# Cover terms as a scaled in-place update on ScalarE, eight pairs' differences on TensorE

**Trace summary.** One profiled execution on the slowest core, in us unless ns is written; L12 is line 12 of the kernel. 1 busy time (PEld: TensorE's weight loads), 2 busy tenths in 40 slices (PEclk: granted clock), 3 DMA queues, 4 the chain that ended last, 5 costly groups with the idle time before them and its releaser, 6 DMA issues.

```text
span 1397.6 us, 11587 instructions
## 1 busy us (share of the span) xinstructions
PE 793.9 (57%) x3134; PEld 409.6 (29%) x3134; DVE 1163.2 (83%) x1419; ACT 817.5 (58%) x649; POOL 486.9 (35%) x504
## 2 busy tenths in 40 slices
PE   0666049999136556555407650599991355555554
PEld 0322024444023333333203320244440233333332
DVE  5788189988889999999548880899888899989995
ACT  0442056437378998989304420564373799879984
POOL 3545034040054454545005440340400554535550
PEclk9998569999669999999757985699996799989998
DMA  7029900003243323332390399000032433373354
GB/s 284 0 34 118 119 0 0 0 0 138 86 133 89 111 88 101 91 98 79 80 203 0 43 118 110 0 0 1 0 138 86 134 98 101 98 195 97 101 128 121
DMA packets 17595, 119.69 MB, mean 86 GB/s; under 512 B 4896, under 2 KB 5152, under 8 KB 14752
## 3 DMA queue, kind: packets, MB, share of 16 engines
q1 hardware_dynamic: 7488, 67.32, 22.6%
q0 software_dynamic: 10080, 52.08, 12.8%
HBM read 61.97 MB, written 28.70 MB: 65 GB/s over the span
## 4 chain that ended last, share of the span: by engine, by line
DVE 33%; PE 25%; DMA 15%; issue 14%; ACT 6%; SPq 3%; POOL 2%; DVEq 1%; ACTq 0%; POOLq 0%
DVE work L377 11%; PE banks L1206 11%; DMA work<-factors,where 7%; PE banks L1164 7%; DMA act_a<-shared 7%; PE banks L1242 4%; DVE work L989 3%; DVE act_a L1096 3%; DVE work L1084 3%; PE banks L1219 3%; SPq L459 2%; DVE shared L976 2%; DVE shared L941 2%; DVE work L1088 2%; ACT shared L742 2%
## 5 line engine op out<-in xcount | busy, mean ns | idle before, releaser
L377 DVE SCALAR_TENSOR_TENSOR work<-work,weight,shared 128x2016 f32<-128x2016 f32 (+2 forms) x252 | 398.4, 1607 | 30.1 <-POOL work L606 21.6
L593 POOL DMA_INDIRECT work<-factors,where x126 | 259.8, 2062 | 401.0 <-DVE work L377 242.0
L766 ACT ACTIVATE work<-work 128x2016 int16<-128x2016 f32 x168 | 314.8, 1875 | 89.8 <-DVE work L377 89.8
L1242 PE MATMUL banks<-work,by_half 128*128 128x336 f16 x1008 | 187.9, 326 | 287.3 <-DVE work L1084 163.9
L989 DVE CUSTOM_DVE_ANT_1 work<-shared 128x4418 uint8<-128x4418 f32 (+2 forms) x56 | 265.0, 4787 | 0.1
L770 ACT ACTIVATE work<-work 128x2016 f16<-128x2016 int8 x112 | 210.9, 1883 | 3.6
L1242 PEld LDWEIGHTS banks<-work,by_half 128*128 128x128 f16 x1008 | 91.1, 102 | 378.7 <-DVE work L1084 196.9
L1242 PE MATMUL banks<-work,by 128*128 128x336 f16 x1008 | 183.0, 321 | 0.0
L1206 PE MATMUL banks<-shared,ident 128*128 128x470 f32 x240 | 112.8, 552 | 41.0 <-DVE shared L941 30.4
L822 DVE BATCH_NORM_STATS2 work<-shared x256 | 100.0, 457 | 29.1 <-DMA shared<-act_a 25.4
L1242 PEld LDWEIGHTS banks<-work,by 128*128 128x128 f16 x1008 | 103.5, 103 | 53.3
(11 more groups left out here) (165 smaller groups left out, 993.2 us busy)
## 6 DMA issues: line engine op xcount, KB each, us to landing
factors<-shared SPq DMA_DIRECT2D x8, 2352.0 KB, 6.9
act_a<-shared SPq DMA_DIRECT2D x32, 576.0 KB, 33.7
shared<-in_x_dram SPq DMA_DIRECT2D x2, 4608.0 KB, 18.8
shared<-act_a SPq DMA_DIRECT2D x16, 576.0 KB, 10.8
out_dram<-act_a SPq DMA_DIRECT2D x6, 1008.0 KB, 11.4
work<-factors,where POOLq DMA_INDIRECT x126, 5.0
out_dram<-act_a SPq DMA_DIRECT2D x2, 912.0 KB, 16.4
out_dram<-act_a SPq DMA_DIRECT2D x2, 336.0 KB, 4.0
```

The costliest lines, as they stand in the source:

```text
L377: eng.scalar_tensor_tensor(out=pt[:, m % NBUF, k0:k1 + 1, :], in0=wins, scalar=weight[:, j:j + 1], in1=f, op0=ALU.mult, op1=ALU.mult).then ...
L593: pool.indirect_dma_start(nb[:, n % NSLOT, at:at + size], None, kept[L].rearrange("p (e o) -> (p e) o", o=1), IndirectOffsetOnAxis(where[: ...
L766: act.activation(first.bitcast(I16), pt[:, m % NBUF].rearrange("p k e -> p (k e)"), ACT.Copy, bias=-0.5, scale=2.0).then_inc(s_q, 1)
L1242: ins = pe.matmul(banks[:, 2 * c + h, 0:HB], lhs[:, :], part.bitcast(F16)[:, at:at + HB], start=(K * ki + k == 0 and lhs is by_half), stop ...
```

**Starting point.**

| what | value |
|---|---|
| time, median of three runs | 1397.95 us |
| the profiled execution | 1399.41 us, span 1397.6 us |
| busy, share of the span | PE 57%, DVE 83%, ACT 58%, POOL 35% |
| L1206, differences, each of the two matrices: x240 | 112.8 and 110.5 us |
| L1219, cover terms, each of the two: x144 | 68.4 and 67.6 us |
| L989, sums of pairs, the 56 longest | 265.0 us |
| first sign (L740) starts, layer one and two | 310.31 and 1009.31 us |
| last clamp (L976) starts, layer one and two | 377.13 and 1076.13 us |

**Computes.**

```python
motif = patches.reshape(B, G, Cg * 9, L).reshape(B, G, 9, Cg, L)      # 3x3 shifts of 4 channels
gram = jnp.einsum('bgjcl,bgjdl->bgjcd', motif, motif)
sq = jnp.einsum('bgjcl,bgjcl->bgjc', motif, motif)
d2 = sq[..., :, None] + sq[..., None, :] - 2.0 * gram
nn_idx = jnp.argmin(jnp.where(eye, jnp.inf, d2), axis=-1)
...
term = jnp.floor(motif * motif_nn * c_max[..., None, None] / Cg)
batch_mask = (jnp.arange(B) != 0).astype(feature.dtype).reshape(B, 1, 1, 1, 1)
out_ser = motif * batch_mask + term
...
for k in range(K * K):
    out = out.at[:, :, :, ki:ki + Hm, kj:kj + Wm].add(ser2[:, :, :, k])
...
x = x + _L1_conv_ref(_gn(x))
```

**Modification.**

`NAPART`, the number of pairs that TensorE differences, goes from 6 to 8, and the two pairs leave `VEC_SUMS`. The inner cover term is no longer formed by TensorE. ScalarE updates `xa` in place for each group of three columns with one linear function: 9 rstd + 1 as the scale and -9 rstd mean as the bias; for the first image the scale is 1 and the bias 0. VectorE works the factors out. ScalarE's order has one such update behind each squared part, and the sign of channel 0 behind part 29 of 32.

```diff
-NAPART = 6
+NAPART = 8
-CLAMP_AT = {27: 0, 31: 1, 34: 2}
+CLAMP_AT = {27: 0, 31: 1, 35: 2}
-TERMS = CG * TERM_STEP
-STEPS_PE = APARTS + TERMS
+COVERS = [(g, max(EDGE, g * GW), min(W - EDGE, (g + 1) * GW)) for g in range(GN)]
+APART_READS = [max([0] + [n + 1 for n, job in enumerate(APART) if c in (job[1], job[4])]) for c in range(CG)]
...
-                def inside(k):
-
-                    act.wait_ge(s_term, STEPS_PE * L + APARTS + k + 1)
...
-                    act.activation(to.rearrange("p (b r) w -> p b r w", b=TERM_BANKS),
-                                   src.rearrange("p b (r w) -> p b r w", w=WI), ACT.Copy).then_inc(s_xterm, 1)
+                def covered(n):
+
+                    g, first, last = COVERS[n]
+                    rows = xa[:, :, EDGE:RA - EDGE, first:last]
+                    act.activation(rows, rows, ACT.Identity, scale=cover_by[:, g:g + 1],
+                                   bias=cover_less[:, g:g + 1]).then_inc(s_covered, 1)
...
                 def sign(c):
...
-                    act.wait_ge(s_term, STEPS_PE * L + APARTS + TERM_STEP * (c + 1))
+                    act.wait_ge(s_apartmm, APARTS * L + PARTS * APART_READS[c])
                     act.wait_ge(s_gram, NSUM * L + VEC_READS[c])
...
+                act.wait_ge(s_by, L + 1)
                 edge(0)
-                square_apart(0)
-                square_apart(1)
-                edge(1)
-                square_apart(2)
-                square(0)
-                square_apart(3)
-                edge(2)
-                for k in range(4, APARTS):
+                covers = iter(range(len(COVERS)))
+                signs_due = {PARTS * APART_READS[0] + 1: 0}
+                for k in range(APARTS):
                     square_apart(k)
-                    if k % PARTS == 1 and k // PARTS < CG:
-                        square(k // PARTS)
-                for c in range(CG):
-                    for k in range(TERM_STEP):
-                        inside(TERM_STEP * c + k)
+                    for n in itertools.islice(covers, 1):
+                        covered(n)
+                    if k in (2, 5):
+                        edge(k // 3 + 1)
+                    if k % PARTS == PARTS - 1 and PARTS < k < PARTS * (CG + 1):
+                        square(k // PARTS - 1)
+                    if k in signs_due:
+                        sign(signs_due[k])
+                for n in covers:
+                    covered(n)
+                for c in range(len(signs_due), CG):
                     sign(c)
...
+                link(dve.tensor_scalar(cover_by[:, :], rstd_a[:, :], nine[:, 0:1], None, ALU.mult))
+                link(dve.tensor_tensor(cover_less[:, :], cover_by[:, :], less_a[:, :], ALU.mult))
+                dve.tensor_scalar(cover_by[:, :], cover_by[:, :], 1.0, None, ALU.add).then_inc(s_by, 1)
...
-                dve.wait_ge(s_xterm, CRED_TERM + TERMS * (L + 1))
+                dve.wait_ge(s_covered, len(COVERS) * (L + 1))
...
-                    ins.then_inc(s_term, 1)
-                pe.wait_ge(s_part, APARTS * (L + 1))
-                with pe.Fori(0, CG // 2) as q:
-                    for k in range(2 * TERM_STEP):
...
-                            for lhs, src in ((ident, xa), (all_nine, fa)):
...
-                        ins.then_inc(s_term, 1)
-
+                    ins.then_inc(s_apartmm, 1)
```

More of the change, by code:

```diff
@@ L1 @@
+import itertools
 from contextlib import ExitStack
@@ L151 @@
 VEC_READS = [max(n + 1 for n, job in enumerate(VEC_SUMS) if c in (job[0][0], job[1][0])) for c in range(CG)]
-CLAMP_AT = {27: 0, 31: 1, 34: 2}
+CLAMP_AT = {27: 0, 31: 1, 35: 2}
 TERM_ROWS, TERM_BANKS = 5, 3
-TERM_STEP = RI // (TERM_ROWS * TERM_BANKS)
 APART_ROWS = [(r, TERM_BANKS, TERM_ROWS) for r in range(0, WR - TERM_BANKS * TERM_ROWS, TERM_BANKS * TERM_ROWS)]
@@ L285, in build @@
         cover = sb("cover", [P, 5, 3])
-        all_nine = sb("all_nine", [P, P])
+        nine = sb("nine", [P, 1])
+        cover_by = sb("cover_by", [P, GN])
+        cover_less = sb("cover_less", [P, GN])
         banks = ctx.enter_context(nc.psum_tensor("banks", [P, 8, 512], F32))
@@ L328, in build @@
         s_cover = sem("shared_rows_zeroed")
-        s_term = sem("term_accumulated")
-        s_xterm = sem("term_in_activation")
+        s_by = sem("cover_factors_ready")
+        s_apartmm = sem("differences_ready")
+        s_covered = sem("cover_in_activation")
         s_edges = sem("edge_step_done")
@@ L359, in build @@
         CRED_T, CRED_ADD = STEPS, STEPS
-        CRED_TERM = 2
         def products_done(eng, t, L, g):
@@ L487, in _ @@
             pool.memset(other_half[:, :], 0.0)
-            pool.memset(all_nine[:, :], 0.0)
             pool.memset(chanavg[:, :], 0.0)
@@ L507, in _ @@
             link(pool.iota(where[:, 0:NJ], [[0, NJ]], base=0, channel_multiplier=CG * FA))
[L508 to L512, removed]
+            link(pool.affine_select(out=ident[:, :], in_=ident[:, :], compare_op=ALU.not_equal, fill=1.0, base=0,
+                                    pattern=[[-1, P]], channel_multiplier=1))
             for to, value in ((by_half, 0.5), (by_128, 128.0), (minus, -1.0)):
@@ L620, in _ @@
             act.wait_ge(s_const, 1)
-            act.sem_inc(s_xterm, CRED_TERM)
             cent = [0]
@@ L697, in edge @@
                     ins.then_inc(s_cov, 1)
-                def inside(k):
-                    act.wait_ge(s_term, STEPS_PE * L + APARTS + k + 1)
[L702 to L705, removed]
-                    act.activation(to.rearrange("p (b r) w -> p b r w", b=TERM_BANKS),
-                                   src.rearrange("p b (r w) -> p b r w", w=WI), ACT.Copy).then_inc(s_xterm, 1)
+                def covered(n):
[3 more added lines that the diff above has]
+                                   bias=cover_less[:, g:g + 1]).then_inc(s_covered, 1)
                 def square_apart(k):
                     n, part = divmod(k, PARTS)
-                    act.wait_ge(s_term, STEPS_PE * L + k + 1)
+                    act.wait_ge(s_apartmm, APARTS * L + k + 1)
                     if k:
@@ L812, in _ @@
             link(dve.tensor_scalar(later_image[:, :], later_image[:, :], 0.5, None, ALU.is_gt))
-            link(dve.tensor_scalar(all_nine[:, :], all_nine[:, :], later_image[:, 0:1], None, ALU.mult))
+            link(dve.tensor_scalar(nine[:, :], later_image[:, :], float(KK), None, ALU.mult))
             link(dve.tensor_scalar(cover[:, :, :], cover[:, :, :], later_image[:, 0:1], None, ALU.mult))
@@ L1207, in _ @@
                                             start=(lhs is ident), stop=(lhs is minus))
-                    ins.then_inc(s_term, 1)
-                pe.wait_ge(s_part, APARTS * (L + 1))
-                with pe.Fori(0, CG // 2) as q:
-                    for k in range(2 * TERM_STEP):
[L1213 to L1216, removed]
-                            for lhs, src in ((ident, xa), (all_nine, fa)):
-                                rows = src[:, bass.ds(q * 2 + k // TERM_STEP, 1), r:r + TERM_ROWS, EDGE:W - EDGE]
-                                ins = pe.matmul(to, lhs[:, :], rows.rearrange("p c r w -> p (c r) w"),
-                                                start=(src is xa), stop=(src is fa))
-                        ins.then_inc(s_term, 1)
+                    ins.then_inc(s_apartmm, 1)
                 pe.wait_ge(s_stat, L + 1)
```

**Effect.** New time over old: 1.0133, so slower.

The changed kernel takes 1416.2 us (median of four runs, 1415.12 to 1418.61), the kernel before 1398.5 us beside it. The ratio is 1.0133, with a 95% interval from 1.0118 to 1.0148: 18 us slower. The profiled execution has a span of 1416.8 us.

A forecast was written before the change was run, and what follows sets the result against it. TensorE's pairs ahead of channel 0's sign were taken as the bound: last clamp 10.0 us later, some 1 us back, so 9 us a layer, 18 in both, giving 1416 us, 8 times in 10 between 1411 and 1420.

The forecast's parts named there:

- Where the limit is: Pair stretch of each layer: TensorE's run of 14.47 us plus ScalarE's 1.45 us step, 16.0 us a pair, sets the sign.
- The strongest case against it: If the seventh pair were squared by 301 us, VectorE's sums would bound: 1379 us; faster by over 0.2% had chance 0.05.
- When the sign is ready: Sign and absolute value of channel 0 on ScalarE, behind part 29: end at 330.2 us, 11.6 us later than before.
- the stall of TensorE: Squares of whole channels now stand behind the short part and stall TensorE less: some 1 us back.
- What follows behind: VectorE from first to last clamp: same seven long sums; a 1.1 us wait and two short sums (0.5) drop out.
- VectorE's two sums: Two long sums of 4.68 us leave VectorE ahead of the first clamp, so it arrives at about 301.1 us.
- The updates on ScalarE: 32 column-group updates of x, 0.8 us each, 25 us of ScalarE, claimed to fit into its waits for TensorE.
- The total: Net loss of 9 us per layer, 18 in both, as the second layer repeats the first.

**Why the prediction was right.**

The forecast was 1416 us, 1411 to 1420, slower with a chance of 0.92. The measured time is 1416.2 us.

**The main cause.** The change made VectorE wait longer for the sign of channel 0. Its idle time ahead of the first clamp rose from 8.6 to 27.75 us in the first layer and from 9.3 to 29.0 us in the second. VectorE came to the clamp 9 us earlier, so the clamp itself started 10.1 us later in layer one. ScalarE's absolute value of channel 0 overwrites the data that TensorE reads for the differences. Before the change six pairs and 14.27 us of cover terms stood ahead of the sign. Now seven of the eight pairs read that channel, at 16.0 us a pair, and the sign was put two parts (9.74 us of TensorE) behind the last of them. With those two parts of delay taken out, and nothing else changed, the kernel took 1397.3 us. With one of the seven exchanged for a pair of channel 1, it took 1397.4 us. Each alone removes the loss.

The wait costs time because of VectorE's order too. By the kernel's lists, the eleven sums that stand behind the first clamp (seven long ones, some 33 us) read only channel 3, so they could run while VectorE waits. No run tried this order.

- **Where the limit is.** The prediction had TensorE's pace of 16.0 us a pair set the sign, and not VectorE's sums. This was so: from the second pair on TensorE did three parts in 14.47 us and the step on ScalarE behind them took 1.45 us, pair after pair, and VectorE stood idle.
- **The strongest case against it.** The prediction gave 1379 us if the seventh pair were squared by 301 us. That sum does not follow from its condition. The sign would still stand two parts behind and end near 321 us (an estimate: 301, then 9.65 for the two parts, 1.45 for the square, 0.8 for the update and 8.3 for sign and absolute value), no earlier than the 318.6 before the change. If VectorE's sums really were the limit, the waits of 8.6 and 1.1 us a layer would go along with the two sums, and the time would be near 1360 us (an estimate from the rows before the change). The kernel with six pairs and the cover term on ScalarE, where the sums are the limit, took 1380.5 us, but by other terms: the two long sums are still on VectorE, and only the waits are gone. That this is near 1379 is chance.
- **When the sign is ready.** Forecast 330.2 us for the end of the absolute value, measured 328.7. The difference is the stall of TensorE that the prediction named and counted apart. With the squares of whole channels behind the short part, six pairs end at 292.4 instead of 294.0: the second to the fourth pair took 16.27 us each before and take 15.98 now, and the first took 18.0 and takes 17.6. Forecast was 1 us for it, measured 1.6, of which 0.2 us is a stretch that began earlier.
- **What follows behind.** From the first clamp to the last 56.9 us were forecast (58.5 less 1.1 and 0.5) and 56.9 measured.
- **VectorE's two sums.** They left and brought VectorE to the clamp at 301.0 us, forecast 301.1. All of this went into the wait.
- **The updates on ScalarE.** The term was sized at 0.8 us each and 25 us a layer and came out at 0.93 and 29.8 us. The mis-size costs next to nothing, as the prediction had all but one of them in ScalarE's idle time, and the one ahead of the sign took 0.9 us: with all of them left out the kernel took 1416.7 us.
- **The total.** Forecast 9 us a layer; the last clamp starts 8.5 us later in the first layer and another 9.8 us in the second (0.5 of it gathered between the two).

That the cover term on ScalarE is by itself a gain of 18 us (1380.5 us with six pairs) is something the prediction did not say. It took both parts of the change as one. The engine that it unloads, TensorE, was the one ahead of the signs of the first three channels, and 14.27 us of cover terms for channel 0 left that path.

**What to carry to other kernels.**

Where an operation overwrites its input in place, the last reader of that input sets how early it can start, so order the readers by what the next engine needs first. Count how many of the moved jobs read the first tile that is needed, not how many there are. Moving work off the busiest engine gains only until the engine that it moves to becomes the one that is waited for; here two pairs (32 us of TensorE a layer) saved 9.4 us of VectorE. A position in an in-order queue is a cost of its own: two parts too late were 19 us over both layers. Look also for work that the waiting engine has behind the wait and could do ahead of it. Test the parts of a combined change one at a time, as one may be worth as much as the other costs.

**What the runs showed of the hardware.**

**After a stop of 6.6 us TensorE went on at half its clock.** In the kernel where one of the seven pairs of channel 0 was exchanged for a pair of channel 1, ScalarE is away for the sign of channel 0 and TensorE stops for 6.6 us in mid-stream. The windows of TensorE there (stretch, length, busy time and instructions, granted clock, DMA share, GB/s):

```profile
299.00:307.80 8.80, 8.80 (x25) 1.00 0.00 0
308.00:311.00 3.00, 0.00 (x0) 1.00 0.00 0
311.00:314.40 3.40, 0.00 (x0) 0.54 0.00 0
314.40:317.40 3.00, 2.95 (x4) 0.50 0.00 0
317.80:330.60 12.80, 12.80 (x34) 0.99 0.44 188
```

The granted clock is 1.00 (2.4 GHz) while the stream runs and in the first 3 us of the gap, 0.54 on average in the rest of the gap, 0.50 (1.2 GHz) for the first matmuls behind it, and 0.99 from about 3 us later. Two matmul records that span 0.95 us at the full clock span 1.94 there. Three parts of a pair took 16.25 us there against 14.47 elsewhere, 1.8 us more, and 16.82 in layer two, 2.4 us more, after a stop of 6.58 us. Both lie on the path and add up to about the 4 us by which that kernel, at 1397.4 us, came out above the 1393 that was expected of it.

**GpSimd's tiny additions took as long as VectorE's sums.** GpSimd adds the parts of each pair with operations on one element per partition. The timelines of GpSimd, in the changed kernel, in the kernel with one of the seven pairs of channel 0 exchanged, and in the kernel before the change:

```profile
333.94 37.20 POOL L583 TENSOR_TENSOR stat<-work 128x1 f32<-128x1 f32 x8
```

```profile
336.59 1.21 POOL L583 TENSOR_TENSOR stat<-work 128x1 f32<-128x1 f32 x8
```

```profile
296.08 14.39 POOL L585 TENSOR_TENSOR stat<-work 128x1 f32<-128x1 f32 x6
```

In the changed kernel eight operations take 37.2 us where VectorE's sums and a clamp run beside them, that is 4.65 us each, the length of one sum (4.67 us). They take 1.21 us, 0.15 us each, where VectorE idles (its wait there is from 336.4 to 342.2). The kernel before the change shows both in one run: the first three of its six operations end at 300.7, 305.4 and 310.0 us, each within 0.1 us of the end of one of VectorE's sums (300.6, 305.3, 310.0), and the other three take 0.5 us together once VectorE stands idle. The Trainium skill, "SBUF — State Buffer", section "Who interferes with whom", states that a VectorE instruction with two inputs in SBUF contends with a GpSimd instruction that reads SBUF, as its second input comes through the shared read interface. The same section calls the shared port pair an exclusive lock. Both kinds of operation here are of that form, and the times agree with it; no run changed the operands to rule out another cause. It costs nothing here: the eight end at 371.1 us, and VectorE has the last sums that TensorE needs beside them at 379.9.
